# Graph network on one core: in the messages stage the edge attributes are loaded ahead of the weights W2 to W4

### Which function is being tuned?

```python
def mish(x):
    return x * jnp.tanh(jax.nn.softplus(x))
src, dst = (edge_index[0], edge_index[1])
edge_feat = jnp.concatenate([x[src], x[dst], edge_attr], axis=-1)
h = mish(edge_feat @ W1 + b1)
messages = mish(h @ W2 + b2)
agg = jax.ops.segment_sum(messages, dst, num_segments=x.shape[0])
u = mish(jnp.concatenate([x, agg], axis=-1) @ W3 + b3)
out = u @ W4 + b4
```

### Which lines change?

SyncE no longer issues W2, W3 and the zero row of `sums` ahead of the attributes. W2's load stands in front of the attributes of tile 4, that of W3 with the zero row in front of tile 7, and that of W4 (which reuses W2's landing buffer) in front of tile 12 instead of 7. VectorE makes W2's halves in front of the attribute subtraction of tile 3 instead of ahead of all tiles. GpSimd starts on the halves of W3 and W4 at tile 8 instead of 6; what is not made by tile 15 is made in the last nine tiles, as before.

```diff
                 sp.dma_start(bias[:, :], row_of_all(b2)).then_inc(weights, 16)
-                for halves, W in weights_to_keep[:2]:
-                    halves.load(st, sp, W)
-                sp.wait_ge(zeroed, 1)
-                sp.dma_start(sums[ZROW:, :], zeros[:, :]).then_inc(zero_row, 16)
 
                 def load(t, s):
+                    if isinstance(t, int) and t == 4:
+                        weights_to_keep[0][0].load(st, sp, weights_to_keep[0][1])
                     if isinstance(t, int) and t == 7:
+                        weights_to_keep[1][0].load(st, sp, weights_to_keep[1][1])
+                        sp.wait_ge(zeroed, 1)
+                        sp.dma_start(sums[ZROW:, :], zeros[:, :]).then_inc(zero_row, 16)
+                    if isinstance(t, int) and t == 12:
                         sp.wait_ge(w2_halves.made, KC)
                         weights_to_keep[2][0].load(st, sp, weights_to_keep[2][1])
                     wait(sp, at_turned, t - 3)
...
-                    if isinstance(t, int) and 6 <= t < 16:
+                    if isinstance(t, int) and 8 <= t < 16:
                         next(filling, None)
...
-                for _ in w2_halves.fill_with(dve, nc.vector):
-                    pass
 
                 def rest_of_attr(t, s):
+                    if isinstance(t, int) and t == 3:
+                        for _ in w2_halves.fill_with(dve, nc.vector):
+                            pass
                     wait(dve, at_hi_made, t + 1)
```

### Where does the old version spend its time?

One profiled execution on the slowest core, in us unless ns is written; L12 is line 12 of the kernel. 1 busy time (PEld: TensorE's weight loads), 2 busy tenths in 40 slices (PEclk: granted clock), 3 DMA queues, 4 the chain that ended last, 5 costly groups with the idle time before them and its releaser, 6 DMA issues. The chain is left out here.

```text
span 3729.8 us, 60985 instructions
## 1 busy us (share of the span) xinstructions
PE 3313.5 (89%) x15219; PEld 2486.9 (67%) x15219; DVE 2653.2 (71%) x5916; ACT 1389.2 (37%) x3126; POOL 1972.6 (53%) x2280
## 2 busy tenths in 40 slices
PE   7999999969999799999687998688797779976998
PEld 6888888846666577777524887677685247742776
DVE  5445433359999599999823998899346868843998
ACT  1111111139998466666543111455212122221222
POOL 0233310047666499999764775333575667754332
PEclk9999999979999899999898999677798989998999
DMA  4333344345554544444296766677454979988998
GB/s 143 123 112 114 113 118 164 133 148 160 162 162 138 166 150 139 146 143 141 94 303 230 216 218 186 198 254 253 124 169 130 354 256 308 315 287 284 291 297 260
DMA packets 410462, 718.10 MB, mean 193 GB/s; under 512 B 111390, under 2 KB 113997, under 8 KB 410333
## 3 DMA queue, kind: packets, MB, share of 16 engines
q1 hardware_dynamic: 344044, 524.77, 42.8%
q0 software_dynamic: 66288, 191.78, 16.8%
HBM read 421.49 MB, written 294.76 MB: 192 GB/s over the span
## 5 line engine op out<-in xcount | busy, mean ns | idle before, releaser
L549 DVE TENSOR_TENSOR sort_res<-sort_p_out,sort_bias 128x512 f32<-128x512 f32 x158 | 108.9, 689 | 266.9 <-PE sort_p_out L280 173.6
L267 PE MATMUL sort_p_out<-sort_w_hi,sort_xT_hi 128*128 128x512 f32 x632 | 247.1, 391 | 0.0
L267 PE MATMUL sort_p_out<-sort_w_lo,sort_xT_hi 128*128 128x512 f32 x632 | 247.1, 391 | 0.0
L2112 POOL TENSOR_TENSOR heads_xt<-heads_xt,heads_shift_row 128x512 f32<-128x512 f32 x79 | 104.4, 1324 | 187.1 <-DMA heads_xt<-x 162.8
L267 PE MATMUL sort_p_out<-sort_w_hi,sort_xT_lo 128*128 128x512 f32 x632 | 182.9, 412 | 0.0
L1109 DVE COPY sums_res<-sums_p_sum 128x512 f32<-128x512 f32 x158 | 108.2, 690 | 91.1 <-DMA sums<-sums_res 61.6
L730 ACT COPY sort_oht<-sort_p_turned 79x125 f32<-79x125 f32 x80 | 20.9, 261 | 338.1 <-PE sort_p_tile L661 338.1
L782 POOL CAST sort_pos_i<-sort_rank 125x1 int32 (+1 forms) x80 | 17.2, 215 | 244.2 <-DVE sort_rank L538 222.0
L295 ACT CAST conv_aT_hi<-conv_p_agg 128x512 fp32r<-128x512 f32 x79 | 46.4, 587 | 253.8 <-PE conv_p_agg L306 253.8
L267 PEld LDWEIGHTS sort_p_out<-sort_w_lo,sort_xT_hi 128*128 128x128 f32 x632 | 119.2, 189 | 26.2
L267 PEld LDWEIGHTS sort_p_out<-sort_w_hi,sort_xT_hi 128*128 128x128 f32 x632 | 118.9, 188 | 25.7
(11 more groups left out here) (476 smaller groups left out, 11119.3 us busy)
## 6 DMA issues: line engine op xcount, KB each, us to landing
sums<-sums_res SPq DMA_DIRECT2D x237, 256.0 KB, 4.6
sums<-attention_w SPq DMA_DIRECT2D x80, 256.0 KB, 2.0
from_src<-sort_res SPq DMA_DIRECT2D x79, 256.0 KB, 2.0
from_dst<-sort_res SPq DMA_DIRECT2D x79, 256.0 KB, 2.2
from_x<-sort_res SPq DMA_DIRECT2D x79, 256.0 KB, 2.0
update_fx<-from_x SPq DMA_DIRECT2D x79, 256.0 KB, 2.7
x<-update_res SPq DMA_DIRECT2D x79, 256.0 KB, 4.1
conv_xt<-x SPq DMA_DIRECT2D x79, 256.0 KB, 3.0
```

The lines of the kernel that those rows point to most:

```text
L267: ins = nc.tensor.matmul(out, x_half[:, i, :], w_half[:, j, :], start=n == 0, stop=n == len(products) - 1)
L549: nc.vector.tensor_tensor(res[n][s % 2][:, :], p_out[n][:, :], bias[n][:, :], ALU.add)\
L2112: nc.gpsimd.tensor_tensor(xt[s][:, :], xt[s][:, :], shift_row[:, :], ALU.add).then_inc(shifted, 1)
```

### What were the times without the change?

| | before |
|---|---|
| median of 3 executions | 3729.21 us (3724.34 to 3735.84) |
| profiled execution, time | 3731.49 us |
| profiled execution, span | 3729.8 us |
| TensorE busy | 3313.5 us (89%) |
| VectorE busy | 2653.2 us (71%) |
| GpSimd busy | 1972.6 us (53%) |
| mean DMA rate | 193 GB/s |
| stage of the messages in the span, about | 771.8 to 1240 us |

### What was predicted before the run?

VectorE and TensorE together bound the full messages stage (296.50 and 297.91 of 300 us busy), so only the ramp could move. 10.3 - 4.0 = 6.3 us off 3729.2 gave about 3723 us, from 3716 to 3729.

### Faster or slower?

Run time stayed within half a per cent, down by 0.23%.

The changed kernel takes 3719.38 us (median of 20 executions, 3713.24 to 3732.2), the kernel before on the same chip 3727.71 us. The ratio is 0.9977, with a 95% interval of 0.9970 to 0.9984: a gain of about 8.6 us (6.0 to 11.2). The profiled execution took 3719.24 us, with a span of 3717.5 us.

The account below looks back on a forecast made before the run.

Parts of the forecast that it names:

- the start: Ramp of the messages stage: TensorE starts at an estimated 781 instead of 791.34, about 10.3 us earlier, everything behind shifted alike.
- the halves: VectorE's W2 halves, before the fourth tile's attribute subtraction: 3.97 us, formerly in dead time, charged in full as 4.0 us.
- The path: Messages stage: stages run one after the other, the full stretch is untouched, and only the ramp can move.
- its two terms: Messages stage ramp: 10.3 us gained at TensorE's start, 4.0 us lost to W2's halves; sum 6.3 us off.
- GpSimd's schedule: W3's halves begin two tiles later, leaving two more pieces of W4's for the tail; neither lies on the path.
- W2 was there in time: At the fourth tile: W2 leaves at about 779, took 10.45 us from issue to use before, and should be there.
- whether a hole of 4 us in TensorE's work would let its clock rise later: Ramp, clock at 0.50: the hole may let it rise later or not, trimming or adding some; no size given.
- The strongest way to the other side: Ramp: late W2, TensorE at half clock some 20 us longer; ends near 3733, above 3740 if gathers are held up.

### Why the start and the halves came out near the forecast, and what the forecast left out

The forecast was 3723 us (3716 to 3729), within 0.3% the likeliest; 3719.38 was measured, 0.23% below before. The path and the signs of its two terms held. The sum was too small, 6.3 us against about 8.6 timed (6.0 to 11.2) and 11.64 in the stage's traces, and it put GpSimd's schedule at nothing. That the time lies so near the forecast is in part luck: both terms erred to the same side by 3.1 us together and 2.2 us were missing, while the whole program gained less than the stage.

Below, "the stage" is the messages stage, which lasted 471.38 us before and 459.74 after in one trace of each. Times "into the stage" count from GpSimd's memset of the zeros, which opens it. The first multiplication is that of tile 0 with W2's halves.

**The main cause.** Before, the first attributes queued behind 2.25 MB (W2, W3 and the zero row), and TensorE did nothing for the first 19.51 us of the stage. With the attributes ahead it starts after 7.10 us, 12.4 earlier. That the queue was the cause is shown by leaving W2 alone in front: the start lay between, at 13.83 us. An earlier start is a gain only as far as the first multiplication comes earlier with it (9.80 us here). What is won by then stays won, since VectorE (296.50 of 300 us) and TensorE are full afterwards: from there to the next stage all eight kernels traced took 435.0 to 437.3 us.

**The start, forecast 10.3 us earlier, measured 12.4.** The step was right and its size too small. The forecast put the start 1.2 us behind the moment at which W1's halves had been complete before (7.98 us into the stage). In the changed kernel they were complete after 6.86 us, and TensorE followed within 0.24 us. In the four kernels with the attributes in front the halves were complete after 6.5 to 6.9 us, in the three with W2 and W3 in front after 7.2 to 8.0; that the two loads beside W1 make this difference is likely and was not tested by itself.

**The halves of W2, forecast at a cost of 4.0 us, measured 3.0.** Left out of the changed kernel, they make the stage 3.03 us shorter. VectorE's 3.9 us of work on them replace a wait of 0.71 us for ScalarE that stands behind them otherwise. W2 was there in time, as forecast: VectorE turned to it 11.0 us after its issue and did not wait. Both parts of the change are needed for the whole gain. With the loads in the new order and the halves made ahead of all tiles, the first multiplication came only 1.95 us earlier than before, because VectorE waited 8.44 us for W2 before it served the first tile; with the halves alone moved to the fourth tile it came 3.20 us later; with both it came 9.80 us earlier. Leaving W2 in front and moving only W3 and the zero row behind, with no halves inside the tiles, gained 7.1 us of the stage.

**GpSimd's schedule, forecast to lie off the path, is worth 1.2 to 2.0 us of the stage.** This is the step that failed. It was true that nobody waits for W3's and W4's halves, but the engine that makes them holds up the one that sets the pace. Beside a subtraction of GpSimd an operation of VectorE took 1.75 us and not 0.68, and in one of the last tiles, where that operation makes h, this left TensorE idle for 2.67 us. Starting GpSimd's work two tiles later moves these subtractions. With the old schedule put back into the changed kernel the last tiles took 1.22 us longer; with the new schedule alone in the kernel before they took 1.52 us less, and 0.46 us more were won ahead of the first multiplication, where a piece of GpSimd's had held up h of tile 1. Most of the loss in the last tiles is the price of TensorE's clock, which fell to half behind the hole in two of the three kernels with the old schedule; in the third it stayed up, and its last tiles took 47.04 us against 47.98. The five kernels with the new schedule took 46.45 to 46.87. The timed executions are too few to show a difference of this size. The page "SBUF — State Buffer" of the Trainium skill says, in "SBUF: two separate sides", that VectorE with two SBUF inputs and a GpSimd operation that reads SBUF take one pair of ports in turns, each for the whole instruction. The traces agree: the operation held up reads two SBUF tiles, began 0.54 us after GpSimd's of 1.75 us and ended 0.54 after it, with 0.68 us of work of its own. GpSimd's subtraction had in turn begun 0.06 us behind another such operation of VectorE, and took 1.75 us where it takes 1.29 elsewhere.

**The sum, by the stage.** 12.4 us from the start, less 3.0 for the halves, 0.4 from GpSimd's piece that no longer meets h of tile 1, 0.6 between the first multiplication and tile 72, and 1.2 in the last tiles make the 11.6 us. The 0.4 is the difference between the kernel before and the changed one without the halves, from TensorE's first work to the first multiplication (14.61 and 14.24 us).

**The clock.** The forecast left open whether a hole of 4 us in TensorE's work would let its clock rise later. The hole was 3.74 us, and the clock rose within the first multiplication, 3.56 us behind its beginning, and before 4.78; this is 0.5 of the 0.6 us above. It can't be put down to the change. In the kernel with GpSimd's schedule put back TensorE started and came to the first multiplication within 0.03 us of the changed kernel, and its clock rose 1.3 us later. Without the halves, and so without the hole, it rose 4.41 us behind the beginning. The strongest way to the other side, a late W2 with a long stretch at half clock, did not come about.

**What stays open.** The stage gained 11.64 us in the traces and the whole program 8.6 us in the timed executions (6.0 to 11.2). The stages behind this one, which are the same in all eight kernels traced, took from 2483.6 to 2495.0 us, without order by kernel. One trace of each can't tell whether a part of the gain is given back there or whether the difference is of that scatter. What sets the moment at which the clock rises or falls, with the same work of TensorE ahead of it, is open too.

### What carries over to other kernels?

Issue first what the first tile needs, and weights in the order in which the pipeline comes to them; but then look which engine would still wait for the weight ahead of its first tile, and move that work in between the first tiles too, or the wait only changes its name. A piece of work that takes VectorE 3.9 us and cost nothing in dead time cost 3.0 us between the first tiles, so the move pays only if it opens a longer wait. Work of GpSimd that nobody waits for can still be on the path by the VectorE operation that it holds up, so it belongs beside VectorE work that nobody waits for.

### What did the runs show of the hardware that was not expected?

- A subtraction of 128x512 on GpSimd and a two-input operation on VectorE hold each other up: GpSimd's took 1.75 us beside it and about 1.29 in other tiles, VectorE's 1.75 and 0.68.
- The same hole of 2.67 us in TensorE's work was followed by transposes at half clock in one kernel (1.12 us for four) and at full clock in another (0.66); the next tile's transposes followed 5.39 and 4.13 us later.
- In two kernels in which TensorE had started and come to the same multiplication at the same time (within 0.03 us), its clock rose to the full level 27.88 us into the stage in one and 29.19 in the other, which was worth 0.6 us.
